# Softmax probabilities turned by DMA transposes instead of TensorE transposes

**Trace summary.** One profiled execution on the slowest core, in us unless ns is written; L12 is line 12 of the kernel. 1 busy time (PEld: TensorE's weight loads), 2 busy tenths in 40 slices (PEclk: granted clock), 3 DMA queues, 4 the chain that ended last, 5 costly groups with the idle time before them and its releaser, 6 DMA issues.

```text
span 427.8 us, 13166 instructions
## 1 busy us (share of the span) xinstructions
PE 383.1 (90%) x4563; PEld 285.0 (67%) x4563; DVE 316.1 (74%) x1039; ACT 275.1 (64%) x739; POOL 114.2 (27%) x99
## 2 busy tenths in 40 slices
PE   0679999999999999999999999999895799998797
PEld 0356676768676766857686676758564688895266
DVE  5957787877878787888778788887877617935872
ACT  1447876887887777878877887887775610043750
POOL 3140423324041414304140522414079100112000
PEclk9999999999999999999999999999995579999999
DMA  7412112020201112020101202000100050000002
GB/s 249 132 28 77 30 38 58 23 50 0 64 17 48 28 43 59 0 64 17 48 16 48 52 13 64 17 11 6 25 18 11 2 198 1 2 2 2 1 25 75
DMA packets 29510, 17.73 MB, mean 41 GB/s; under 512 B 7600, under 2 KB 29232, under 8 KB 29488
## 3 DMA queue, kind: packets, MB, share of 16 engines
q1 hardware_dynamic: 28672, 17.05, 14.6%
q10 hardware_dynamic: 816, 0.39, 0.3%
HBM read 11.67 MB, written 1.05 MB: 30 GB/s over the span
## 4 chain that ended last, share of the span: by engine, by line
PE 40%; issue 20%; ACT 19%; DVE 15%; DMA 2%; DVEq 2%; ACTq 1%; SPq 1%
PE pj L1224 10%; PE pj L1020 8%; PE pj L1027 4%; PE oo L1065 3%; PE oo L1277 3%; PE ss L1044 3%; ACT pr L468 3%; ACT ot L480 3%; DMA wst<-in_L_attn_Wv_dram 2%; ACT ge L460 2%; ACT v L460 2%; PE tp L1051 2%; DVE ri L703 2%; ACT q L460 2%; ACT k L460 2%
## 5 line engine op out<-in xcount | busy, mean ns | idle before, releaser
L1020 PE MATMUL pj<-xT,wsp 128*128 128x512 f16 x384 | 95.1, 384 | 5.8 <-DVE xT L659 1.6
L475 ACT ACTIVATE pr<-pr,ri 128x208 f32<-128x208 f32 x128 | 59.6, 466 | 56.1 <-DVE ri L703 53.3
L355 POOL TENSOR_TENSOR wsc<-wst,rw 128x768 f32<-128x768 f32 x15 | 22.0, 1469 | 165.3 <-PE pj L1072 102.1
L775 DVE TENSOR_TENSOR pt<-tp,pt 128x256 f16<-128x256 f32 x128 | 52.8, 413 | 16.9 <-ACT pt L488 16.9
L468 ACT ACTIVATE pr<-ssc,mn 128x208 f32<-128x208 f32 x128 | 59.2, 463 | 7.0 <-DVE mn L694 6.4
L1044 PE MATMUL ss<-k,q 128*128 128x128 f16 (+2 forms) x1152 | 62.3, 196 | 0.2 <-DVE k L684 0.2
L1044 PEld LDWEIGHTS ss<-k,q 128*128 128x128 f16 x1152 | 60.8, 99 | 2.1 <-DVE k L684 0.3
L1020 PEld LDWEIGHTS pj<-xT,wsp 128*128 128x128 f16 x384 | 32.7, 98 | 44.2 <-DVE q L684 5.3
L694 DVE CUSTOM_DVE_ANT_0 ssc<-ss,mask,sc 128x208 f32<-128x208 f32 x128 | 54.1, 423 | 0.2
L1051 PE MATMUL tp<-identf,pr 128*128 128x128 f32 x128 | 40.0, 313 | 14.3 <-ACT pr L475 13.1
L488 ACT ACTIVATE pt<-tp 128x256 f16<-128x256 f32 x128 | 47.6, 372 | 7.8 <-PE tp L1052 7.0
(11 more groups left out here) (147 smaller groups left out, 668.2 us busy)
## 6 DMA issues: line engine op xcount, KB each, us to landing
wo_st<-in_L_attn_Wo_dram SPq DMA_DIRECT2D x1, 2048.0 KB, 11.3
vext<-v SPq DMA_DIRECT2D x32, 64.0 KB, 2.0
wst<-in_L_attn_Wk_dram SPq DMA_DIRECT2D x15, 128.0 KB, 2.2
wst<-in_L_attn_Wq_dram SPq DMA_DIRECT2D x15, 128.0 KB, 2.2
wst<-in_L_attn_Wv_dram SPq DMA_DIRECT2D x15, 128.0 KB, 2.2
vext<-v SPq DMA_DIRECT2D x32, 48.0 KB, 1.9
x_sb<-_attn_hidden_states_dram SPq DMA_DIRECT2D x2, 512.0 KB, 5.2
vext<-v SPq DMA_DIRECT2D x32, 32.0 KB, 2.1
```

The source lines that it names most:

```text
L475: nc.scalar.activation(pr[:, b, 0:KEYS], pr[:, b, 0:KEYS], ACT.Copy, scale=ri[:, b:b + 1]).then_inc(s_nm, 1)
L775: V.tensor_tensor(pt[:, s % 2, 1, :], tp[s % 2][:, 0:2 * P], pt[:, s % 2, 0, :], ALU.subtract).then_inc(s_lo, 1)
L1020: last = mm(pj[:, bank, :], wsp[:, a, lw, m, c, :], xT[:, c, lx, i * 512:(i + 1) * 512], start=n == 0, stop=n == len(passes) - 1)
```

**Timings so far.**

- time, median of 3 runs: 428.45 us (428.38 to 429.43)
- the profiled execution's own time; its span: 429.61 us; 427.8 us
- busy over the span: PE, PEld, DVE, ACT, POOL: 383.1, 285.0, 316.1, 275.1, 114.2 us
- stretch 50 to 90 us: PE, DVE, ACT busy, granted clock: 38.71, 31.63, 31.98 of 40 us, 1.00
- stretch 250 to 290 us: PE, DVE, ACT busy, granted clock: 38.73, 32.53, 31.87 of 40 us, 1.00
- nine score matmuls of one tile (L1044): 0.48 us
- row minimum of one tile (L694), with the read of its accumulator: 0.50 us
- six PV matmuls of one tile (L1065), on the chain: 0.35 us
- a projection block of six matmuls (L1020): 1.47 us
- weight load of 128 KB (wst) from issue to landing; its time on SP's queue: 2.2 us; 0.42 us

**Computes.**

```python
scores = jnp.einsum('bhqd,bhkd->bhqk', q, k) * SCALING + mask   # |i - j| < 32, or i < 16, or j < 16
attn = jax.nn.softmax(scores.astype(jnp.float32), axis=-1).astype(q.dtype)
out = jnp.einsum('bhqk,bhkd->bhqd', attn, v)
out = out.transpose(0, 2, 1, 3).reshape(bsz, q_len, NUM_HEADS * HEAD_DIM) @ Wo
...
x = x + _L0_attn_ref(_layernorm(x, axis=-1), Wq, Wk, Wv, Wo)
x = x + _L0_ffn_ref(_layernorm(x, axis=-1), w1, b1, w2, b2)
```

**Change tried.** ScalarE multiplies the exponentials by the reciprocal and writes the high fp16 part at once (ph), VectorE computes the low part beside it, and SP issues one DMA transpose per tile that turns both parts (128 partitions x 512 fp16, 128 KB) into pt. The two TensorE transposes, the copy of the high part out of PSUM and the subtraction out of PSUM go. ph and pt have four buffers each. SP's order is rewritten, so that value copies and weight loads stand between the turns of a head. PV of tile t stays one step behind, and its last tile of a head now comes in the first step of the next head; the first pair of heads is written out ahead of the loop.

```diff
-        pr = sb("pr", [P, 2, 2 * P])
-        pt = sb("pt", [P, 2, 2, 2 * P], F16)
+        pr = sb("pr", [P, 2, KEYS])
+        ph = sb("ph", [P, 4, 2, 2 * P], F16)
+        pt = sb("pt", [P, 4, 2, 2 * P], F16)
...
+        def behind(p, a, t):
+
+            return (p, a, t) if t >= 0 else (p - 1 + a, 1 - a, t + ST)
+
+        def turned(p, a, t):
+
+            return 16 * (p * 4 + a * 2 + t // 4)
+
+        LAG = 1
...
+            def turn(p, a, t):
+
+                n = unit(p, a, t)
+                sp.wait_ge(s_lo, n + 3)
+                sp.sem_inc(s_due[3], 1)
+                if n is not 0:
+                    sp.wait_ge(s_pv, n - 1)
+                    sp.sem_inc(s_due[3], 1)
+                sp.dma_start_transpose(pt[:, t % 4, :, :].rearrange("p l (b q) -> p (l b) q", b=2),
+                                       ph[:, t % 4, :, :].rearrange("p l k -> p (l k)")).then_inc(s_pt[t % 4], 16)
 
             def phase(p, a, loads, projects):
-                if loads:
-                    sp.wait_ge(s_wsp, p * 2 + a + 2)
-                    load(p * 2 + a + 3, 1 - a)
-                if projects:
-                    outside(p, 1 - a, vs(p, a, 0))
+                for s in range(ST):
+                    if s + 1 < ST or projects:
+                        turn(*((p, a, s + 1) if s + 1 < ST else (p + a, 1 - a, 0)))
+                    if s == 2 and loads:
+                        sp.wait_ge(s_wsp, p * 2 + a + 2)
+                        load(p * 2 + a + 3, 1 - a)
+                    if projects and s in (4 + 2 * a, 7):
+                        outside(s == 7, 1 - a, vs(p, a, 0))
...
                 if wait:
-                    act.wait_ge(s_tr, n - 1)
-                nc.scalar.activation(pr[:, b, 0:KEYS], ssc[:, b, :], ACT.Exp, bias=mn[:, b:b + 1], scale=-1.0,
+                    act.wait_ge(s_lo, n + 1)
+                nc.scalar.activation(pr[:, b, :], ssc[:, b, :], ACT.Exp, bias=mn[:, b:b + 1], scale=-1.0,
                                      accum_out=rs[:, b:b + 1]).then_inc(s_ex, 1)
 
-            def norm(p, a, t):
+            def high(p, a, t):
                 n = unit(p, a, t)
-                b = t % 2
                 act.wait_ge(s_rc, n + 1)
-                nc.scalar.activation(pr[:, b, 0:KEYS], pr[:, b, 0:KEYS], ACT.Copy, scale=ri[:, b:b + 1]).then_inc(s_nm, 1)
+                if not (p is 0 and a == 0 and t < 4):
+                    act.wait_ge(s_pt[t % 4], turned(p, a, t))
+                nc.scalar.activation(ph[:, t % 4, 0, 0:KEYS], pr[:, t % 2, :], ACT.Copy,
+                                     scale=ri[:, t % 2:t % 2 + 1]).then_inc(s_hi, 1)
...
-                    act.wait_ge(s_tr, unit(p, a, s) + 1)
-                    act.wait_ge(s_pv, unit(p, a, s) + 1)
-                    nc.scalar.activation(pt[:, s % 2, 0, :], tp[s % 2][:, 0:2 * P], ACT.Copy).then_inc(s_hi, 1)
                     if s + 1 < ST or follows:
-                        norm(*((p, a, s + 1) if s + 1 < ST else (p + a, 1 - a, 0)))
...
-                    if s == 5:
+                    if s == 4 + LAG:
                         ohi(p, a, 0)
-                    if a == 1 and s == 3:
-                        ohi(p, 0, 1)
+                    if s == LAG and not (p is 0 and a == 0):
...
+            def low(p, a, t):
+                n = unit(p, a, t)
+                dve.wait_ge(s_hi, n + 2)
+                V.scalar_tensor_tensor(ph[:, t % 4, 1, 0:KEYS], pr[:, t % 2, :], ri[:, t % 2:t % 2 + 1],
+                                       ph[:, t % 4, 0, 0:KEYS], ALU.mult, ALU.subtract).then_inc(s_lo, 1)
...
-                    dve.wait_ge(s_hi, unit(p, a, s) + 1)
-                    V.tensor_tensor(pt[:, s % 2, 1, :], tp[s % 2][:, 0:2 * P], pt[:, s % 2, 0, :],
-                                    ALU.subtract).then_inc(s_lo, 1)
...
+                    if s + 1 < ST or follows:
+                        low(*((p, a, s + 1) if s + 1 < ST else (p + a, 1 - a, 0)))
...
-            def transposed(p, a, t):
-                n = unit(p, a, t)
-                pe.wait_ge(s_nm, n + 2)
-                pe.wait_ge(s_lo, n + 1)
-                nc.tensor.transpose(tp[t % 2][:, 0:P], pr[:, t % 2, 0:P], identf[:, :])
-                nc.tensor.transpose(tp[t % 2][:, P:2 * P], pr[:, t % 2, P:2 * P], identf[:, :]).then_inc(s_tr, 1)
-
             def attend(p, a, t):
                 if t % 4 == 0:
                     pe.wait_ge(s_olo, p * 4 + a * 2 + t // 4 + 1)
-                pe.wait_ge(s_lo, unit(p, a, t) + 3)
+                pe.wait_ge(s_pt[t % 4], turned(p, a, t) + 16)
                 c0 = NG if t == 0 else 0
...
-                        m = pt[:, t % 2, lp, c0:P] if own == 0 else pt[0:EXT, t % 2, lp, P + c0:2 * P]
+                        m = pt[:, t % 4, lp, c0:P] if own == 0 else pt[0:EXT, t % 4, lp, P + c0:2 * P]
...
-                    transposed(p, a, s)
...
-                    if s == 1:
+                    if s == LAG:
                         pe.wait_ge(s_vlo, vs(p, a, 0) - 1)
                         pe.wait_ge(s_vx[a], p * 64 + 64)
-                    if s == ST // 2:
+                    if s == LAG + ST // 2 - 1:
                         pe.wait_ge(s_vlo, vs(p, a, 0))
                         pe.wait_ge(s_vx2[a], p * 32 + 32)
-                    if s >= 1:
-                        attend(p, a, s - 1)
+                    if s >= LAG or not (p is 0 and a == 0):
+                        attend(*behind(p, a, s - LAG))
                     for name, first, end in beside[s]:
                         beside_block(p, a, names, name, first, end)
-                attend(p, a, ST - 1)
```

More of the change, by code:

```diff
@@ L184, in build @@
         s_out = sem("s_out")
-        s_due = [sem(f"s_due{i}") for i in range(3)]
+        s_due = [sem(f"s_due{i}") for i in range(4)]
         s_warm = sem("s_warm")
@@ L216, in build @@
         s_rc = sem("s_rc")
-        s_nm = sem("s_nm")
-        s_tr = sem("s_tr")
+        s_pt = [sem(f"s_pt{i}") for i in range(4)]
         s_hi = sem("s_hi")
@@ L289, in _, with outside @@
             sp.dma_start(b2r[:, :], b2_in.rearrange("(a d) -> a d", a=1).to_broadcast([P, D])).then_inc(s_wo, 16)
-            def outside(p, a, n):
+            def outside(second, a, n):
                 H = ST // 2
[L295 to L303, removed]
@@ L305, in phase @@
-            def phase(p, a, loads, projects):
-                if loads:
-                    sp.wait_ge(s_wsp, p * 2 + a + 2)
-                    load(p * 2 + a + 3, 1 - a)
-                if projects:
-                    outside(p, 1 - a, vs(p, a, 0))
+                if not second:
+                    sp.wait_ge(s_vlo, n + 1)
+                    sp.dma_start(vext[0:HALF, a, :, 1:H + 1, :], v[P - HALF:P, a, :, 0:H, :]).then_inc(s_vx[a], 16)
+                    sp.dma_start(vext[HALF:2 * HALF, a, :, 0:H - 1, :], v[0:HALF, a, :, 1:H, :]).then_inc(s_vx[a], 16)
+                    for l in range(2):
+                        sp.dma_start(vext[2 * HALF:EXT, a, l, :, :],
+                                     v[0:NG, a, l, 0:1, :].to_broadcast([NG, ST, DH])).then_inc(s_vx[a], 16)
+                else:
+                    sp.wait_ge(s_vlo, n + 2)
+                    sp.dma_start(vext[0:HALF, a, :, H + 1:ST, :], v[P - HALF:P, a, :, H:ST - 1, :]).then_inc(s_vx2[a], 16)
+                    sp.dma_start(vext[HALF:2 * HALF, a, :, H - 1:ST - 1, :], v[0:HALF, a, :, H:ST, :]).then_inc(s_vx2[a], 16)
@@ L312, in _ @@
             sp.wait_ge(s_z, 5)
-            outside(0, 0, 0)
+            outside(False, 0, 0)
+            outside(True, 0, 0)
             sp.wait_ge(s_wlo, 2)
@@ L316, in _ @@
             load(2, 0)
-            with sp.Fori(0, LAST - 1) as p:
+            turn(0, 0, 0)
+            phase(0, 0, True, True)
+            phase(0, 1, True, True)
+            with sp.Fori(1, LAST - 1) as p:
                 phase(p, 0, True, True)
@@ L322, in _ @@
             phase(LAST, 0, False, True)
+            phase(LAST, 1, False, False)
             sp.wait_ge(s_pv, 2 + ST * NH)
@@ L485, in phase @@
                 for s in range(ST):
-                    act.wait_ge(s_tr, unit(p, a, s) + 1)
-                    act.wait_ge(s_pv, unit(p, a, s) + 1)
-                    nc.scalar.activation(pt[:, s % 2, 0, :], tp[s % 2][:, 0:2 * P], ACT.Copy).then_inc(s_hi, 1)
                     if s + 1 < ST or follows:
-                        norm(*((p, a, s + 1) if s + 1 < ST else (p + a, 1 - a, 0)))
+                        high(*((p, a, s + 1) if s + 1 < ST else (p + a, 1 - a, 0)))
                     if s == 0:
@@ L502, in phase @@
                         exp(*((p, a, s + 2) if s + 2 < ST else (p + a, 1 - a, s + 2 - ST)))
-                    if s == 5:
+                    if s == 4 + LAG:
                         ohi(p, a, 0)
-                    if a == 1 and s == 3:
-                        ohi(p, 0, 1)
+                    if s == LAG and not (p is 0 and a == 0):
+                        ohi(p - 1 + a, 1 - a, 1)
                     if a == 0 and s == ST - 1:
```

(35 more changed lines are left out.)

**After the run.** The kernel now needs 9.9% more time.

The kernel after takes 471.69 us (468.57 to 472.25, 4 runs) against 428.67 us before: a ratio of 1.099, 95% interval [1.094, 1.104], 43.0 us slower. Each time given here is the median of a kernel's fast runs; the kernel with the copies issued by ScalarE also had one slow run, of 461.99 us, which is left out. Its profiled execution has a span of 470.5 us and a mean granted clock of 0.913 (before: 427.8 us, 0.972).

What follows compares the result with a forecast made beforehand. The prediction took TensorE as nearly full in the head loop, with DMA transposes and SP's queue adding delay. From 428 us, 40 us of queue against 28 us of gain gave 12, plus 6: 446 us, range 408 to 530 us.

Steps and rivals of the forecast that it cites:

- the gain: Head loop: 28 us taken off over 128 steps for two TensorE transposes fewer, some 0.22 us of queue per step.
- the allowance of 3.5 us for a turn: Head loop: at 2.43 us a step, a DMA transpose may take 3.5 us before time is lost.
- 40 for the queue: SP's queue: if 2.5 us per head of copies and weight loads are not absorbed, 40 us are lost.
- 6 for the turn: Head loop: 6 us added for a DMA transpose slightly over its allowance of 3.5 us.
- TensorE is full in the head loop, 2.43 us a step: Head loop: TensorE's units are busy 38.7 of every 40 us; one query tile of one head takes 2.43 us.
- Two transposes fewer on TensorE give 28 us: Head loop: removing two TensorE transposes saves some 0.22 us of queue per step, 28 us over 128 steps.
- The low part takes about as long as the subtraction that it replaces: VectorE, each step: the 0.41 us subtraction gives way to one of about the same length from SBUF.
- A turn may take 3.5 us before time is lost: Head loop: three steps at 2.43 us against 3.8 us plus the DMA transpose leave it 3.5 us.
- a ring closed over three steps: Scores, row minimum, low part, DMA transpose, PV, projection block: 3.8 us plus the transpose, with about 0.6 us for handovers.
- A turn takes 3 to 4 us: SP's queue: a 128 KB DMA transpose estimated at 3 to 4 us, from a plain 64 KB copy landing in 2.0 us.
- SP's queue delays turns behind copies and loads, 40 us unabsorbed: Six value copies and three weight loads take 4.9 us of queue per head; 2.5 us unabsorbed per head cost 40 us.
- The way to the other side, 408 us: Transposes land in under 3 us, queue gaps are absorbed, TensorE stays full: ends at 408 us; chance of faster 0.32.

**Why the prediction was right on the side and wrong on the size.**

The main cause of the slowdown is that PV waits for probabilities that a DMA has still to turn and land: TensorE stood 62.4 us at the PV matmuls in the kernel after, and with PV reading the parts before they were turned, without that wait, the kernel took 444.75 us instead of 471.69 us, 26.9 of the 43.0 us lost. The other 15.9 us stayed: VectorE's low part of the probabilities became longer, and TensorE waited for projection banks instead. With that low part cut to 16 of 208 columns besides, the time was 429.68 us, level with before. The change also moved the reads of a head's output into an earlier step; what that is worth no run shows.

With PV two steps behind the turn in place of one, the kernel took 426.56 us, and the waits for turns fell to 11.7 us. That gives back 45.1 us, more than the waits alone: the same constant also moves the reads of a head's output to a later step, TensorE's idle time before the projection matmuls is 16.2 us there against 32.7 us in the kernel without the wait for turns, and the low parts take 61.8 us against 73.8 us. These shares were not taken apart.

The prediction said 446 us; 471.69 us was measured, inside the range of 408 to 530 us and on the side forecast, with more than twice the loss (43.0 us against 17.5 us). Two steps failed. The one that made the forecast too small is the gain: it took off 28 us for two TensorE transposes fewer, with a VectorE operation of about the old length, and with no wait for turns at all the kernel was 15.9 us slower than before. That is 44 us too low. The other is the allowance of 3.5 us for a turn: a turn took 2.4 us, inside it, and PV waited all the same. The waits for turns were put at 46 us in all (40 for the queue, 6 for the turn) and measured 26.9 us, 19 us too high. The two errors partly cancel, so that 446 us came as near as it did by luck. Point by point:

- *TensorE is full in the head loop, 2.43 us a step.* Right, and it is why its idle time at PV goes into the time at all.
- *Two transposes fewer on TensorE give 28 us.* This step failed, and it is the larger miss. The work went, the gain did not come: with no wait for turns the kernel took 444.75 us, and with the low part cut short besides 429.68 us. TensorE's freed time turned into waits for projection banks that ScalarE and VectorE empty: 28.0 us before the projection matmuls in that last kernel, 5.8 us in the kernel before. With PV two steps behind, about 2 us of the 28 arrived.
- *The low part takes about as long as the subtraction that it replaces.* In the median (434 ns against 406 ns), but not in the mean (554 ns against 413 ns): some took up to 1,402 ns. In the kernel without the wait for turns, the low part cut short was worth 15.1 us.
- *A turn may take 3.5 us before time is lost.* This step failed too. It came from a ring closed over three steps of mean length, with every operation starting as soon as its input is there. In the kernel, with TensorE waiting for no turn, PV starts 2.5 us after its low part in the median, and less than 2.6 us after it in 80 of 128 tiles, where an undelayed turn needs 2.6 us. With the value copies out of SP's queue, and turns issued about 0.2 us after their low parts (save those at the weight loads), PV still stood 47.2 us and the kernel took 456.79 us.
- *A turn takes 3 to 4 us.* Too long: it takes 2.4 us from issue to landing and 1.19 us of the queue. The Trainium skill, "VectorE: DVE Perf Modes", section "The three transpose paths", gives 1,309 ns for a DMA transpose of 128x128 bf16 against 390 ns on TensorE. The order of the two is the same here, where a TensorE transpose of 128x128 fp32 took 0.33 us in the median; no run here has a turn of that size.
- *SP's queue delays turns behind copies and loads, 40 us unabsorbed.* The mechanism is there, 2.1 and 3.4 us between low part and turn for two tiles in a row, but the term was sized more than twice too large. Leaving the copies out was worth 14.9 us, or some 4 us more if the later start of that kernel's first turn is taken off; issuing them from ScalarE was worth 16.6 us (455.05 us). The weight loads' share was not tried by itself.
- *The way to the other side, 408 us.* Its own terms give 428 - 28 = 400 us and not 408. It did not happen: a turn did land in under 3 us, but one step of slack was too short even for that.
- *The clock* was no term of the sum. From 50 to 330 us the granted clock averaged 0.92, against 0.99 before: TensorE, with idle gaps between its blocks, was at 1.2 GHz for parts of the loop (one block of six projection matmuls, behind waits of 0.58 and 0.50 us, took 2.72 us with a granted clock of 0.51; another took 1.46 us at 1.00), and 384 equal projection matmuls took 111.2 us instead of 95.1 us. With PV two steps behind they took 97.2 us. How much of these 16.1 us reached the end was not measured by itself.

These are differences of kernels, each with its own clock and order, and they do not add up elsewhere: with PV two steps behind, the same short low part was worth nothing (430.41 us). What holds that kernel at 426 to 430 us stays open; its waits for turns are 11.7 us in 14 places.

**What to carry to other kernels.**

When work is moved from a full engine to a DMA, compare the DMA's issue-to-landing time with the slack between producer and consumer as the engines' orders place them, at the shortest steps, and not with the mean step; here one step was too short for 2.4 us, and with two steps the waits fell from 62.4 to 11.7 us. Four buffers on each side did not help as long as the consumer came one step behind. When the constant that sets the distance also moves other work, time a kernel with the wait taken away as well: it showed 26.9 us, where the constant gave 45.1 us. Keep other transfers out of a queue that has become part of a ring (the value copies there cost 15 to 17 us), and don't count time freed on one engine as won before the engines that empty its output have been shown to have room.

**What the runs showed of the hardware.**

A DMA transpose of 128 partitions by 512 fp16 within SBUF (128 KB) held SP's queue for 1.19 us and landed 2.4 us after issue (maximum 4.5 us), against 0.60 us and 2.0 us for a plain copy of 64 KB in the same kernel.

VectorE's low part, a three-operand operation from SBUF alone, stretches when GpSimd works beside it. The timeline of after:
```profile
162.62 1.64 POOL L389 TENSOR_TENSOR wsp<-wsc,wsp 128x768 f16<-128x768 f32 x1
...
163.11 1.39 DVE L740 SCALAR_TENSOR_TENSOR ph<-pr,ri,ph 128x208 f16<-128x208 f32 x1 [0.20 <-ACT ph L507]
```
The low part starts while GpSimd's subtraction runs (until 164.26 us) and ends 0.24 us after it, 1.39 us for what takes 0.43 us alone. Durations (ns min/median/max, first and last start) of the subtraction in the kernel before, which had one input in PSUM, of the low part after, and of the low part cut to 16 columns, without the wait for turns:
```profile
L775 DVE TENSOR_TENSOR pt<-tp,pt x128: 394/406/427, 32.7 to 341.4; 128x256 f16<-128x256 f32 x128
```
```profile
L740 DVE SCALAR_TENSOR_TENSOR ph<-pr,ri,ph x128: 423/434/1402, 31.4 to 381.0; 128x208 f16<-128x208 f32 x128
```
```profile
L741 DVE SCALAR_TENSOR_TENSOR ph<-pr,ri,ph x128: 224/235/980, 31.3 to 340.8; 128x16 f16<-128x16 f32 x128
```
In the trace of after, the 96 low parts with no GpSimd operation beside them took 423 to 436 ns. The 32 that overlapped one took 920 ns in the mean, and all 31 of over 0.5 us ended 0.23 us after the GpSimd operation that they had started beside. That is where the mean of 554 ns comes from. In the kernel before, 35 of the subtractions overlapped GpSimd's work and none took more than 426 ns. The Trainium skill, "SBUF — State Buffer", section "SBUF: two separate sides", says that VectorE and GpSimd share one pair of ports as an exclusive lock, taken by a VectorE operation with two SBUF inputs against a GpSimd operation that reads SBUF, and that whichever comes second is blocked. The traces agree with that, for the operation with two SBUF inputs (up to 1,402 ns) and for the one without (at most 427 ns in all); no run here took GpSimd's work away.
